# Conditioning weights gathered as 128 quarter rows, placed by two engines, with x's second half issued earlier

## The edit

The table is laid out as 800 rows of 1 KB (four quarters per state, each with the channel innermost), and the token list is repeated on the host so that all 128 partitions gather one quarter each. The row is now 4 x state + (partition mod 4), from an iota on GpSimd and three small DVE operations. The transpose works on 128 x 256. Of the four blocks of each half of `diag`, DVE copies two and ACT two. A GpSimd memset behind the gather's issue releases the sync engine, which then loads x's second half. `diag` stands directly behind `x_sb`, and both begin at a multiple of 2 KB; the tiles behind them move.

```diff
--- before.py
+++ after.py
@@ -26,6 +26,8 @@
 BLOCKS = TOKENS // 128
 GROUPS = BATCH * CHAN // 128
 SLOTS = 4
+QUARTERS = 4
+ROW = CHAN * COND // QUARTERS
 
 WARM_UP = 16
 UNITS = 2 * PAIRS
@@ -71,13 +73,17 @@
         sh_dp_hi = sb("sh_dp_hi", [128, TIME], f32r)
         sh_dp_lo = sb("sh_dp_lo", [128, TIME], f32r)
         sh_inter_parts = sb("sh_inter_parts", [128, 2, HALF], f32r)
-
         x_sb = sb("x_sb", [128, GROUPS, TIME])
-        itok_sb = sb("itok_sb", [BATCH, 1], i32)
-        table_row = sb("table_row", [BATCH, 1], i32)
-        gathered = sb("gathered", [BATCH, CHAN * COND])
-        turned = sb("turned", [CHAN, COND, BATCH])
         diag = sb("diag", [128, GROUPS, 128])
+
+        itok_sb = sb("itok_sb", [128, 1], i32)
+        place = sb("place", [128, 1], i32)
+        quarter = sb("quarter", [128, 1], i32)
+        table_state = sb("table_state", [128, 1], i32)
+        table_row = sb("table_row", [128, 1], i32)
+        issued = sb("issued", [1, 1])
+        gathered = sb("gathered", [128, ROW])
+        turned = sb("turned", [128, ROW // CHAN, GROUPS, QUARTERS])
 
 
         rw_raw = sb("rw_raw", [128, KC, LOGITS])
@@ -121,11 +127,15 @@
         dp_in = [sem(f"dp_in{s}") for s in range(2)]
         route_in = [sem(f"route_in{s}") for s in range(2)]
         route_first_in = [[sem(f"route_first_in{s}{h}") for h in range(2)] for s in range(2)]
+        place_ready = sem("place_ready")
+        index_step = sem("index_step")
         table_row_ready = sem("table_row_ready")
+        gather_issued = sem("gather_issued")
         gather_in = sem("gather_in")
         turned_ready = sem("turned_ready")
         diag_zero = sem("diag_zero")
         diag_ready = sem("diag_ready")
+        diag_act_ready = sem("diag_act_ready")
         ident_step = sem("ident_step")
         h_ps_ready = sem("h_ps_ready")
         h_hi_ready = sem("h_hi_ready")
@@ -173,6 +183,12 @@
 
         block = ctx.enter_context(nc.Block())
 
+        def place_block(copy, half, j):
+
+            rows, g = slice(32 * j, 32 * j + 32), slice(4 * half, 4 * half + 4)
+            out = diag[rows, g, rows].rearrange("c g (q d) -> c g q d", q=QUARTERS)
+            return copy(out, turned[rows, :, g, :].rearrange("c d g q -> c g q d"))
+
 
         @block.sync
         def _(sp):
@@ -194,7 +210,7 @@
                              ).then_inc(dp_in[s], 16)
 
             load_x(0)
-            sp.wait_ge(gather_in, 16)
+            sp.wait_ge(gather_issued, 1)
             load_x(1)
             load_gu(0, 0)
             load_gu(1, 1)
@@ -274,6 +290,7 @@
 
         @block.gpsimd
         def _(pool):
+            pool.iota(place[:, :], [[0, 1]], base=0, channel_multiplier=1).then_inc(place_ready, 1)
             pool.memset(ident[:, :], 0.0).then_inc(ident_step, 1)
             pool.wait_ge(ident_step, 1)
             pool.affine_select(out=ident[:, :], in_=ident[:, :], compare_op=ALU.not_equal, fill=1.0,
@@ -282,7 +299,8 @@
             pool.indirect_dma_start(
                 out=gathered[:, :], out_offset=None, in_=cond_w,
                 in_offset=bass.IndirectOffsetOnAxis(ap=table_row[:, 0:1], axis=0),
-                bounds_check=STATES - 1, oob_is_err=False).then_inc(gather_in, 16)
+                bounds_check=STATES * QUARTERS - 1, oob_is_err=False).then_inc(gather_in, 16)
+            pool.memset(issued[:, :], 0.0).then_inc(gather_issued, 1)
 
             def weight(i, j, first):
 
@@ -313,6 +331,11 @@
         def _(act):
             act.wait_ge(rw_in, 16)
             act.activation(rw_hi[:, :, :], rw_raw[:, :, :], ACT.Copy).then_inc(rw_hi_ready, 1)
+            act.wait_ge(diag_zero, 1)
+            act.wait_ge(turned_ready, 1)
+            for half in range(2):
+                for j in range(2, 4):
+                    place_block(act.copy, half, j).then_inc(diag_act_ready, 1)
 
             def split_gu(i, s, first):
 
@@ -438,21 +461,23 @@
         @block.vector
         def _(dve):
             dve.memset(diag[:, :, :], 0.0).then_inc(diag_zero, 1)
+            dve.wait_ge(place_ready, 1)
+            dve.tensor_scalar(quarter[:, :], place[:, :], QUARTERS - 1, None, ALU.bitwise_and
+                              ).then_inc(index_step, 1)
             dve.wait_ge(itok_in, 16)
-            dve.tensor_scalar(table_row[:, :], itok_sb[:, :], 0.0, float(STATES - 1), ALU.max, ALU.min
-                              ).then_inc(table_row_ready, 1)
+            dve.tensor_scalar(table_state[:, :], itok_sb[:, :], 0.0, float(STATES - 1), ALU.max, ALU.min
+                              ).then_inc(index_step, 1)
+            dve.wait_ge(index_step, 2)
+            dve.scalar_tensor_tensor(table_row[:, :], table_state[:, :], float(QUARTERS), quarter[:, :],
+                                     ALU.mult, ALU.add).then_inc(table_row_ready, 1)
 
             dve.wait_ge(gather_in, 16)
-            dve.transpose(turned[:, :, :], gathered[:, :].rearrange("b (c d) -> b d c", d=COND)
-                          ).then_inc(turned_ready, 1)
+            dve.transpose(turned[:, :, :, :], gathered[:, :]).then_inc(turned_ready, 1)
             dve.wait_ge(diag_zero, 1)
             dve.wait_ge(turned_ready, 1)
-            by_place = turned[:, :, :].rearrange("c d (g j) -> c j g d", j=4)
             for half in range(2):
-                g = slice(4 * half, 4 * half + 4)
-                for j in range(4):
-                    dve.tensor_copy(diag[32 * j:32 * j + 32, g, 32 * j:32 * j + 32], by_place[:, j, g, :]
-                                    ).then_inc(diag_ready, 1)
+                for j in range(2):
+                    place_block(dve.tensor_copy, half, j).then_inc(diag_ready, 1)
             dve.wait_ge(rw_hi_ready, 1)
             dve.tensor_tensor(rw_lo[:, :, :], rw_raw[:, :, :], rw_hi[:, :, :].bitcast(f32), ALU.subtract
                               ).then_inc(rw_ready, 1)
@@ -628,7 +653,8 @@
             def condition(half):
 
                 pe.wait_ge(x_in[half], 16)
-                pe.wait_ge(diag_ready, 4 * half + 4)
+                pe.wait_ge(diag_ready, 2 * half + 2)
+                pe.wait_ge(diag_act_ready, 2 * half + 2)
                 for k in range(KC):
                     for g in range(GROUPS // 2):
                         gg = half * (GROUPS // 2) + g
@@ -798,8 +824,10 @@
     arrays = {
         "x": np.ascontiguousarray(x.reshape(BATCH * CHAN, TIME)),
         "x_t": np.ascontiguousarray(x.reshape(TOKENS, TIME).T),
-        "itok": np.ascontiguousarray(itok_B_1_198).reshape(BATCH, 1),
-        "cond_w": np.ascontiguousarray(np.asarray(L0_cond_weights).reshape(STATES, CHAN * COND)),
+        "itok": np.ascontiguousarray(np.repeat(
+            np.asarray(itok_B_1_198).reshape(GROUPS, 4).T, QUARTERS, axis=1)).reshape(128, 1),
+        "cond_w": np.ascontiguousarray(np.asarray(L0_cond_weights).reshape(
+            STATES, CHAN, QUARTERS, COND // QUARTERS).transpose(0, 2, 3, 1)).reshape(STATES * QUARTERS, ROW),
         "router_w": router,
         "gu_w": np.ascontiguousarray(gu_all),
         "dp_w": np.ascontiguousarray(dp_all),
```

## What the kernel has to compute

```python
w = weights[conditions]                          # (32, 32, 32): one 32 x 32 matrix per batch entry
h = jnp.einsum('bct,bcd->bdt', x, w)             # conditioning
logits = h @ gate_w.T                            # h as 1024 tokens of 256
topv, topi = jax.lax.top_k(logits, 8)
rw = softmax(topv)
inter = silu(gate) * up                          # gate, up = h @ gu_w[e].T, for all 64 experts
out = einsum(inter * W[:, :, None], dp_w)        # W holds rw at topi and 0 elsewhere
out = out + sigmoid(h @ sh_gate1.T) * shared(h)
result = x + out
```

## Baseline

| what | value |
|---|---|
| three runs | 289.3, 291.12, 291.4 us; median 291.12 us |
| profiled execution | 289.31 us, span of its trace 287.8 us |
| PE busy | 280.2 us (97% of the span) |
| DVE, ACT, POOL busy | 187.8, 115.6, 109.1 us |
| granted TensorE clock | 1.0 |
| software DMA queue (the gather) | 48 packets, 0.13 MB |
| x, two loads of 512 KB | 3.6 us median from issue to landing |

### One profiled run, no edit

How to read it: one execution, slowest core, us unless ns; L and a number is a source line. 1 busy time by engine, 2 the same in 40 slices (tenths; PEclk the granted TensorE clock), 3 DMA queues, 4 the chain that set the end, 5 groups by cost and what they waited for, 6 DMA issues and landing times.

```text
span 287.8 us, 4454 instructions
## 1 busy us (share of the span) xinstructions
PE 280.2 (97%) x1264; PEld 231.9 (81%) x1264; DVE 187.8 (65%) x263; ACT 115.6 (40%) x215; POOL 109.1 (38%) x73
## 2 busy tenths in 40 slices
PE   7699999999999999999999999999999999999995
PEld 7578878788888888888888888888888888888883
DVE  2888588865756576666656676667656766576553
ACT  2468554334334433344344334343344233433340
POOL 2000396524443444334433443344434443344330
PEclk9999999999999999999999999999999999999999
DMA  3632589554332344444233344443233454433003
GB/s 101 219 91 57 138 272 247 149 128 127 86 112 79 114 119 128 128 128 116 83 107 95 109 128 128 128 110 114 91 103 98 123 128 128 128 91 89 2 0 146
DMA packets 17600, 33.55 MB, mean 117 GB/s; under 512 B 2650, under 2 KB 8282, under 8 KB 17596
## 3 DMA queue, kind: packets, MB, share of 16 engines
q1 hardware_dynamic: 17548, 33.37, 41.1%
q0 software_dynamic: 48, 0.13, 0.1%
HBM read 32.18 MB, written 1.31 MB: 116 GB/s over the span
## 4 chain that ended last, share of the span: by engine, by line
PE 90%; DMA 3%; ACT 2%; DVE 2%; issue 1%; POOL 0%; SPq 0%; DVEq 0%; POOLq 0%
PE acc L624 10%; PE acc L626 10%; PE acc L625 10%; PE gate_ps L624 10%; PE gate_ps L626 10%; PE gate_ps L625 10%; PE up_ps L624 9%; PE up_ps L626 9%; PE up_ps L625 9%; PE acc L635 1%; DMA gathered<-in_cond_w,table_row 1%; DMA route_bc<-routing_dram 1%; DMA routing_dram<-route_t 1%; DVE turned L446 1%; DMA itok_sb<-in_itok 1%
## 5 line engine op out<-in xcount | busy, mean ns | idle before, releaser
L295 POOL TENSOR_TENSOR inter<-inter,route_bc 128x512 f32<-128x512 f32 x64 | 104.5, 1634 | 166.5 <-DVE inter L486 160.2
L486 DVE TENSOR_TENSOR inter<-silu_sb,up_ps 128x512 f32<-128x512 f32 x64 | 44.0, 688 | 72.5 <-PE up_ps L626 69.5
L336 ACT ACTIVATE silu_sb<-gate_ps 128x512 f32<-128x512 f32 x64 | 38.2, 598 | 99.9 <-PE gate_ps L626 99.8
L492 DVE TENSOR_TENSOR inter_lo<-inter,inter_hi 128x512 fp32r<-128x512 f32 x64 | 76.3, 1194 | 0.1
L624 PE MATMUL acc<-inter_hi,dp_hi 128*128 128x512 f32 x128 | 50.0, 391 | 0.2 <-DVE inter_lo L492 0.2
L624 PE MATMUL gate_ps<-h_hi,gu_hi 128*128 128x512 f32 x128 | 50.0, 391 | 0.0
L624 PE MATMUL up_ps<-h_hi,gu_hi 128*128 128x512 f32 x128 | 49.9, 390 | 0.0
L626 PE MATMUL gate_ps<-h_hi,gu_lo 128*128 128x512 f32 x128 | 49.8, 389 | 0.0
L626 PE MATMUL up_ps<-h_hi,gu_lo 128*128 128x512 f32 x128 | 49.8, 389 | 0.0
L625 PE MATMUL acc<-inter_lo,dp_hi 128*128 128x512 f32 x128 | 49.8, 389 | 0.0
L625 PE MATMUL gate_ps<-h_lo,gu_hi 128*128 128x512 f32 x128 | 49.8, 389 | 0.0
(11 more groups left out here) (74 smaller groups left out, 199.6 us busy)
## 6 DMA issues: line engine op xcount, KB each, us to landing
route_bc<-routing_dram SPq DMA_DIRECT2D x60, 256.0 KB, 3.8
gu_raw<-in_gu_w SPq DMA_DIRECT2D x32, 256.0 KB, 3.4
dp_raw<-in_dp_w SPq DMA_DIRECT2D x32, 128.0 KB, 2.0
x_sb<-in_x SPq DMA_DIRECT2D x2, 512.0 KB, 3.6
route_bc<-routing_dram SPq DMA_DIRECT2D x8, 128.0 KB, 3.0
xt_sb<-in_x_t SPq DMA_DIRECT2D x1, 1024.0 KB, 7.1
out_t<-out_sb SPq DMA_DIRECT2D x3, 256.0 KB, 2.1
routing_dram<-route_t SPq DMA_DIRECT2D x2, 130.0 KB
```

Of the source, the lines that this page charges most:

```text
L295: pool.tensor_tensor(inter[:, j, :], inter[:, j, :], route_bc[:, s, half * HALF:(half + 1) * HALF], ALU.mult).then_inc(weighted, 1)
L336: act.activation(silu_sb[:, j % 2, :], gate_ps[:, j % 2, :], ACT.Silu).then_inc(silu_done, 1)
L486: dve.tensor_tensor(inter[:, j, :], silu_sb[:, j % 2, :], up_ps[:, j % 2, :], ALU.mult).then_inc(gated, 1)
L492: dve.tensor_tensor(inter_lo[:, j, :], inter[:, j, :], inter_hi[:, j, :].bitcast(f32), ALU.subtract).then_inc(inter_ready, 1)
```

## On the chip

New time over old: 0.994, so faster.

The kernel after takes 288.34 us (median of 12 runs, 287.93 to 289.01), the kernel before 290.46 us (12 runs beside it, 289.25 to 291.86). The ratio is 0.994, with a 95% interval of 0.9921 to 0.9958: 0.4% to 0.8% faster. The two medians are 2.1 us apart, a ratio of 0.993, which lies inside the interval.

The account below looks back on a forecast made before the run. TensorE was taken to bound the kernel, fed by a serial opening. The terms -1.4 - 0.5 + 0.2 + 0.4 gave -1.3 us, so 289.8 us, 80% range 287.8 to 291.5 us.

Parts of the forecast that it names:

- The 1.3 us: Whole kernel: the opening's savings less its added costs, 1.3 us less, some 0.4%.
- The transpose: DVE transpose in the opening: walks 256 columns instead of 1024, about 0.5 us instead of 1.94 us, 1.4 us less.
- Two copies on ACT beside two on DVE: First half of diag: two copies on each engine instead of four in a row, 0.57 us less, summed as 0.5 us.
- may take 0.1 us back: Copies into diag: ACT's own start and slightly slower copies may cost 0.1 us of the gain.
- A second index operation: Ahead of the gather: a second dependent index operation of 0.14 us and its semaphore, 0.2 us added.
- The gather of 128 rows and its indices: Opening: slower issue on GpSimd and later landing of 128 indices, together about 0.4 us added, the least certain term.
- The earlier issue of x's second half: Load of x: goes out about 2 us earlier, needed because TensorE reaches conditioning's second half sooner.
- its feared cost: Gather's tail: early x load may brush it; in the strongest opposing case it delays landing by another 1 us.
- Alignment: Addresses of x and diag: touch only the 3.81 us of conditioning, given no gain.
- What the opening gains or loses should arrive at the end almost whole, and nothing larger can come of it: TensorE after the opening: busy 249.24 of the last 253 us, so the opening's change passes through and caps the gain.

Follow-up runs that it names:

- three later comparisons: The unchanged kernel before, run beside three later groups of test kernels: medians 289.57 us (33 runs), 290.33 us (23 runs) and 290.04 us (23 runs).
- the first comparison: The unchanged kernel before run beside the kernel after, 12 runs each: 290.46 us against 288.34 us, ratio 0.994.
- four variants: The kernel after with old addresses, with late x, with quarter rows alone, with the transposed x's load later: 288.29, 288.32, 289.02, 288.96 us.

## Looking back

### Why the prediction was right in its direction and short in its size

The main cause of the measured outcome is that conditioning's operand `diag` is ready 1.1 us earlier (first conditioning matmul at 8.66 us instead of 9.77 us), and that TensorE's pause between warm-up and conditioning shrinks with it, so that its clock was never seen to fall there. The profiles show pauses of 2.44 us before and 0.47 us after; 1.11 us of the difference is the earlier `diag`, most of the rest a warm-up that took 6.50 us in one execution and 5.73 us in the other. The earlier `diag` is worth 1.1 us in the traces and 1.2 us by the medians of the runs at full clock, 289.5 us before and 288.3 us after. The clock is worth about 1.7 us in the part of before's executions in which the clock fell, 25 of 79 in the three later comparisons. Half of the 12 runs of before in the first comparison were of that length (their clock is not on record), which puts its median at 290.46 us and the distance at 2.1 us instead of 1.2 us.

The forecast of 289.8 us was 291.12 us, the median of three runs of before of which two were long, less 1.3 us. The 1.3 us come close to what the opening gave, 1.1 us. They lie 0.8 us below the measured distance, because they have no term for the clock, and the starting value lies 0.7 us above the 290.46 us of twelve runs. That the measured 288.34 us is inside the stated range of 287.8 to 291.5 us is owed to the range's width.

Point by point:

- **The transpose, forecast 1.4 us shorter: right.** A quarter of the columns took a quarter of the time, 1.94 us to 0.46 us, 1.48 us less. With the quarter rows alone (all copies on one engine, x late, old addresses) conditioning began at 8.87 us, 0.90 us earlier, so they are the change's core.
- **Two copies on ACT beside two on DVE, forecast 0.5 us less: mis-sized.** From DVE's first copy to the first matmul it went from 1.26 us to 0.96 us, 0.30 us less. ACT needs 0.41 us for a copy that takes DVE 0.26 us; "may take 0.1 us back" should have been 0.3 us. The Trainium skill ("VectorE: DVE Perf Modes", on the TRN2 errata) gives ScalarE a larger fixed cost per instruction than VectorE. The trace agrees in direction; an estimate by that table, 352 cycles at 1.2 GHz or 293 ns for 128 elements, is below the measured 406 ns, which decides.
- **A second index operation, forecast 0.2 us: right.** Two operations of 0.15 and 0.16 us stand where one of 0.14 us stood, 0.19 us more with the semaphore.
- **The gather of 128 rows and its indices, forecast 0.4 us together: right in sum, 0.49 us, but placed wrongly.** The indices' landing took 0.44 us of it (1.61 us to 2.05 us), and the gather itself 0.05 us, 3.03 us instead of 2.99 us for four times the rows. GpSimd took 0.12 us more to issue it, which lies inside the gather's time. The Trainium skill ("DMA: Bandwidth & Descriptors", on the anatomy of a DMA from GpSimd) says that many descriptors can be emitted before their number shows in the time. GpSimd's 1.19 us for 128 rows beside 1.07 us for 32 agrees; the profile counts 48 packets in that queue in both kernels.
- **The earlier issue of x's second half, "which conditioning's second half needs": this step failed.** It went out at 5.4 us instead of 6.5 us, 1.1 us earlier and not 2 us. With the load put back behind the gather's landing, conditioning took 3.89 us instead of 3.81 us, and the kernel 288.32 us. The gather took 3.02 us so and 3.03 us beside the early load, so the early issue and its feared cost are both next to nothing. That could be estimated from the profiles: issued at 7.13 us, a load of 3.6 us (the median of before) is in at about 10.7 us, and the first half's matmuls end at about 8.66 + 1.9 = 10.6 us (1.9 us is half of the 3.81 us).
- **Alignment, forecast nothing: right.** The new kernel with the old addresses took 288.29 us, the old kernel with the new addresses 289.74 us beside 289.57 us.
- **"What the opening gains or loses should arrive at the end almost whole, and nothing larger can come of it": the first half held (spans 1.2 us apart for 1.11 us in the opening), the second half failed, and it is the step that made the forecast of 1.3 us short of 2.1 us.** The prediction noted that three times of before stood 2 us apart and gave this no cause. It was two kinds of execution. In the long kind the granted clock falls to 0.50, the 1.2 GHz level, around the start of conditioning. The one profile of such a run of the old kernel (with a load moved that plays no part in the opening) has 5.44 us of conditioning instead of 3.81 us. The cause is shown from both sides. With only the warm-up lengthened (20 instead of 16 matmuls) the old kernel had no such run in 12, at 289.46 us. With only the warm-up shortened (12 matmuls) the new kernel had seven in 12, at a median of 289.89 us against 288.14 us for its others; with 16 matmuls it had none in 12, nor had its four variants in 46. Whether it is the length of the pause alone that counts, or also how much warm-up ran ahead of it, these runs do not separate. The Trainium skill ("TensorE: Matmul & The Clock Gate", Part 1, on the clock gate) says that activity holds the array at 2.4 GHz and that an idle stretch sends it back to 1.2 GHz. The traces agree with both levels and with the idle stretch ahead of the fall, 1.98 and 2.57 us in the two profiles that show one; but after a pause of 2.94 us another profile kept the full clock.

Two explanations did not hold: that the moved tiles, or the 1 MB load of the transposed x among the first refills, made the old kernel's long runs. The new kernel with the old addresses had no long run in 11, the old kernel with the new addresses had three in 12. The load moved one loop turn later left a long run in the old kernel (291.86 us, 1 of 13) and made neither kernel faster (at full clock 290.26 us beside 289.73 us for the unchanged old kernel, and 288.96 us for the new one). Open is also why that kernel had only 1 long run in 13, where the unchanged one beside it had 11 in 23. And a smaller thing: with the quarter rows alone the runs lie 0.7 us above those of the full change, of which the copies on ACT explain 0.2 us by the start of conditioning. Its profile shows another 0.87 us in a wait for an `inter_lo` part at 55 us, but not why it arose.

### What to carry to other kernels

When the times of a kernel fall into two clusters, find out what the upper one is before pricing a change: a median moves with the share of each, and one profile shows only one of them. Where TensorE waits out a serial opening, let the warm-up reach close to the first real matmul (here a pause of 1.6 us was short enough in 12 runs of 12); a change that shortens the wait may earn the clock as well, and lengthening the warm-up is the cheaper test of it. Spreading a small gather, and the transpose behind it, over all partitions was nearly free in the gather itself (0.05 us) and cut the transpose by 1.48 us, but its indices cost 0.63 us ahead of it. Where two engines share copies and one needs 0.41 us for what takes the other 0.26 us, an even split gives little.

### What was not expected of the hardware

- The clock fell in some executions of one and the same program and not in others: in 25 of 79 of the kernel before, and in 6 of 33, 11 of 23 and 8 of 23 of its groups. The pause alone does not tell which: a profiled execution kept 1.00 after a pause of 2.94 us (the old kernel with `diag` at its new address), another fell after 1.98 us. In one profile it fell at 8.2 us, 2.1 us after the warm-up's end and still in the pause, in the other shortly after 10.1 us, 0.3 us into conditioning. No fall was seen in the five profiled executions whose pause was below 1.7 us.
- The warm-up's 32 instructions took between 5.26 and 6.50 us in executions of kernels with the same warm-up, and so the pause behind it varied by about as much as the change shortened it. The instructions begin at a rate of 6 or 7 in a microsecond and later of 11, and the step comes at another time in each execution: the stretch from 6 to 7 us has 11 in the profile of before and 7 in that of the kernel after. The granted clock reads 1.00 in both, so that column does not show this.
- Loading 128 indices of four bytes to 128 partitions took 2.05 us to land, 32 of them 1.61 us: 0.44 us for 0.4 KB.
